# A graph network on one core: scatter and placing change roles, gather slots freed for an early start

## The diff under test

The scatter now takes the `dst` records, which carry the relation too, and place builds the `src` records, of one value for each edge where there were two: one one-hot row less for each column on VectorE, and one product less on TensorE. The `dst` rank stage comes first; the gate of the relations stands between the rank stages. Relation gathers are dealt out anew: 120 begin behind the scatter, 50 in the spread of the first attend pass, none ahead of the plain passes. The ring `RST` has a buffer of its own. The scratch of spread and scans leaves `G`, and ScalarE copies the rows of the first two groups of an attend pass ahead of the spread's work.

```diff
-REL_GAP = {1: (0, 65), 2: (65, 105), 3: (105, 145), 4: (145, 220)}
-REL_SPREAD = {1: (220, 290), 2: (290, 360), 3: (360, T)}
+REL_EARLY = 60
+REL_FRONT = 120
+REL_GAP = {4: (170, 220), 5: (280, 310), 6: (370, 390)}
+REL_SPREAD = {0: (120, 170), 1: (220, 280), 2: (310, 370), 3: (390, T)}
+ORDERS = ("dst", "src")
...
-        RST = early[:, 0:RS * (D + 1)].rearrange("p (q d) -> p q d", d=D + 1)
+        RST = sb("RST", [P, RS, D + 1])
...
-        PRD = G_flat[:, 0:3 * U * B * H].rearrange("p (k n) -> p k n", k=3)
-        SEG = [G_flat[0:CH, n * 4 * 4 * P:(n + 1) * 4 * 4 * P].rearrange("p (h n) -> p h n", h=H) for n in range(2)]
-        CAR = [G_flat[:, n * 4 * T:(n + 1) * 4 * T].rearrange("p (h t) -> p h t", h=H) for n in range(2)]
+        PRD = Hh[:, 2560:2560 + 3 * U * B * H].rearrange("p (k n) -> p k n", k=3)
+        SEG = [Hh[0:CH, n * 4 * 4 * P:(n + 1) * 4 * 4 * P].rearrange("p (h n) -> p h n", h=H) for n in range(2)]
+        CAR = [OHA[:, n * 3 * T:(n + 1) * 3 * T].rearrange("p (h t) -> p h t", h=3) for n in range(2)]
...
+        def relation_stores(eng, first, last):
+            for t in range(first, last):
+                q = t % RS
+                eng.wait_ge(rel_got[q], 16 * (t // RS + 1))
+                eng.dma_start(rel_rows[t, :, :], RST[:, q, :]).then_inc(rel_put[q], 16)
...
             for s_, turns in zip(s_sorted, STAGE_TURNS):
                 sp.wait_ge(s_, 16 * SC_U * turns)
+            sp.dma_start(rec["dst"][:, 0:T * 4], records.rearrange("(p t) f -> p (t f)", p=P)).then_inc(s_rec, 16)
             sp.wait_ge(s_rused, 1 + 2 * SC_TURNS)
             sp.dma_start(X3[:, 0:B - 1, :], x[0:(B - 1) * P, :].rearrange("(b p) d -> p b d", p=P)).then_inc(s_loadx, 16)
-            sp.dma_start(rec["src"][:, 0:T * 4], records.rearrange("(p t) f -> p (t f)", p=P)).then_inc(s_rec, 16)
...
+            relation_stores(sp, REL_EARLY, REL_FRONT)
             for n, o in enumerate(("src", "dst")):
                 sp.wait_ge(s_low, n + 1)
                 sp.dma_start(low_rows[o].rearrange("(c t) e -> t c e", t=CH),
...
             pool.wait_ge(s_rec, 16)
+            pool.wait_ge(s_relst, 16)
+            relation_gathers(0, REL_FRONT)
...
-                if heads == H:
+                if kind == "attend":
                     relation_gathers(*REL_SPREAD[before(n, "attend")])
...
                     for k in range(VC):
-                        for part in range(2):
-                            ins = nc.tensor.matmul(ps[:, 1 + part, 0:T], V_lane[g][0:EP, k, part, :], V_tile[g][0:EP, k, :],
-                                                   start=first and k == 0, stop=last and k == VC - 1)
+                        ins = nc.tensor.matmul(ps[:, 1, 0:T], V_lane[g][0:EP, k, :], V_tile[g][0:EP, k, :],
+                                               start=first and k == 0, stop=last and k == VC - 1)
...
+            def first_rows(n):
+                if PASSES[n][1] == "dst":
+                    act.wait_ge(s_rec, 16)
+                else:
+                    act.wait_ge(s_placed, 1)
+                if n:
+                    act.wait_ge(s_rows, n * (GROUPS + 1))
+                gather_rows(n, 0, 0, 0)
+                gather_rows(n, 0, 1, 1)
...
-                    gather_rows(i, g + 1, 1 - g)
                     if kind == "attend":
                         look_ahead(i, g + 1, 1 - g)
+                    if not last:
+                        gather_rows(n, i, g + 2, g)
...
+            relation_stores(act, 0, REL_EARLY)
...
                 elif step[0] == "spread":
                     l = step[1]
+                    first_rows(l + 3 if l else 0)
+                    relation_stores(act, *REL_SPREAD[l])
...
                 def one_hots(k, g, st, col):
-                    v.tensor_scalar(V_tile[g][0:EP, k, :], V_iota[0:EP, :], V_st[st][:, 2, col:col + 1], None, ALU.is_equal)
-                    v.tensor_scalar(V_lane[g][0:EP, k, 0, :], V_iota[0:EP, 0:P], V_st[st][:, 3, col:col + 1],
-                                    V_st[st][:, 0, col:col + 1], ALU.is_equal, ALU.mult)
-                    return v.tensor_scalar(V_lane[g][0:EP, k, 1, :], V_iota[0:EP, 0:P], V_st[st][:, 3, col:col + 1],
-                                           V_st[st][:, 1, col:col + 1], ALU.is_equal, ALU.mult)
+                    v.tensor_scalar(V_tile[g][0:EP, k, :], V_iota[0:EP, :], V_st[st][:, 1, col:col + 1], None, ALU.is_equal)
+                    return v.tensor_scalar(V_lane[g][0:EP, k, :], V_iota[0:EP, 0:P], V_st[st][:, 2, col:col + 1],
+                                           V_st[st][:, 0, col:col + 1], ALU.is_equal, ALU.mult)
...
-            rank(0, "src")
-            rank(1, "dst")
+            rank(0, "dst")
+            gate()
+            rank(1, "src")
             place()
```

More of the change, by code:

```diff
@@ L72 @@
 RS = 6
-REL_GAP = {1: (0, 65), 2: (65, 105), 3: (105, 145), 4: (145, 220)}
-REL_SPREAD = {1: (220, 290), 2: (290, 360), 3: (360, T)}
+REL_EARLY = 60
[3 more added lines that the diff above has]
+ORDERS = ("dst", "src")
+MIDDLE = N // 2
 PRODUCTS = ["w_layer", "w_in", "ws0", "ws1", "ws2", "w_out", "w1", "w2", "wn", "msg", "upd"]
@@ L145, in gnn_program @@
         rel_rows = nc.dram_tensor("relation_rows", (T, P, D + 1), F32).ap()
-        records = nc.dram_tensor("records_src", (P * T, 4), I32).ap()
+        records = nc.dram_tensor("records_dst", (P * T, 4), I32).ap()
         X = sb("X", [P, B * D])
@@ L260, in gnn_program @@
         G_flat = G[:, :, :].rearrange("p u d -> p (u d)")
-        PRD = G_flat[:, 0:3 * U * B * H].rearrange("p (k n) -> p k n", k=3)
-        SEG = [G_flat[0:CH, n * 4 * 4 * P:(n + 1) * 4 * 4 * P].rearrange("p (h n) -> p h n", h=H) for n in range(2)]
-        CAR = [G_flat[:, n * 4 * T:(n + 1) * 4 * T].rearrange("p (h t) -> p h t", h=H) for n in range(2)]
+        PRD = Hh[:, 2560:2560 + 3 * U * B * H].rearrange("p (k n) -> p k n", k=3)
+        SEG = [Hh[0:CH, n * 4 * 4 * P:(n + 1) * 4 * 4 * P].rearrange("p (h n) -> p h n", h=H) for n in range(2)]
+        CAR = [OHA[:, n * 3 * T:(n + 1) * 3 * T].rearrange("p (h t) -> p h t", h=3) for n in range(2)]
+        assert SPU * U * P // 2 <= 2560 and 2560 + 3 * U * B * H <= 5900 and 6 * T <= 3 * U * P
         R_key, R_prod = (HY[0:EP, n * EC:(n + 1) * EC] for n in range(2))
@@ L282, in gnn_program @@
         assert R_at + 9000 <= 2 * B * D
-        V4 = A[0:EP, 9 * EC:13 * EC].rearrange("p (f c) -> p f c", f=4)
-        V_st = [HY[0:EP, n * 4 * SC_U:(n + 1) * 4 * SC_U].rearrange("p (f c) -> p f c", f=4) for n in range(2)]
+        V4 = A[0:EP, 9 * EC:12 * EC].rearrange("p (f c) -> p f c", f=3)
+        V_st = [HY[0:EP, n * 3 * SC_U:(n + 1) * 3 * SC_U].rearrange("p (f c) -> p f c", f=3) for n in range(2)]
         V_at = 8 * SC_U + 24
@@ L289, in gnn_program @@
                   for n in range(2)]
-        V_lane = [HY[:, 5000 + n * VC * P:5000 + (n + 1) * VC * P].bitcast(F16).rearrange("p (c s n) -> p c s n", s=2, n=P)
+        V_lane = [HY[:, 5000 + n * VC * P:5000 + n * VC * P + VC * P // 2].bitcast(F16).rearrange("p (c n) -> p c n", n=P)
                   for n in range(2)]
@@ L296, in gnn_program @@
         V_s = HY[:, 0:T]
-        V_n = [HY[:, n * T:(n + 1) * T].bitcast(I32) for n in range(1, 6)]
         V_x = [HY[:, n * T:(n + 1) * T] for n in range(6, 10)]
@@ L330, in gnn_program @@
         s_sorted = [sem(f"sorted{k}") for k in range(2)]
-        s_rec, s_placed = sem("records_loaded"), sem("dst_records_placed")
+        s_rec, s_placed = sem("dst_records_loaded"), sem("src_records_placed")
         s_vst, s_vhot, s_vps, s_vsum, s_vsum_ps = (sem(n) for n in (
@@ L336, in gnn_program @@
         s_ohc = sem("bf16_rows_ready")
+        s_gatein = sem("gate_inputs_loaded")
         s_rhot, s_rturn, s_rcopy, s_rpre, s_rlook, s_rtaken, s_rused = (sem(n) for n in (
@@ L375, in gnn_program @@
         R4 = A[0:EP, 13 * EC:13 * EC + 4 * (D + 1)].rearrange("p (q d) -> p q d", d=D + 1)
-        R4t = A[0:EP, 0:4 * D].rearrange("p (q d) -> p q d", d=D)
+        R4t = G_flat[0:EP, 2700:2700 + 4 * D].rearrange("p (q d) -> p q d", d=D)
         assert 13 * EC + 4 * (D + 1) <= B * W
@@ L384, in load_blocks @@
             return regs
-        RAW_LOADS = 2 + len(VECS) + 3 + 1
+        RAW_LOADS = 2 + len(VECS)
         block = ctx.enter_context(nc.Block())
+        def relation_stores(eng, first, last):
[3 more added lines that the diff above has]
+                eng.dma_start(rel_rows[t, :, :], RST[:, q, :]).then_inc(rel_put[q], 16)
         @block.sync
@@ L415, in _ @@
             sp.dma_start(X3[0:LAST, B - 1, :], x[(B - 1) * P:N, :]).then_inc(s_loadx, 16)
-            for n, o in enumerate(("src", "dst")):
+            for n in range(3):
+                sp.dma_start(sc[:, n:n + 1], scalars[n].partition_broadcast(P)).then_inc(s_gatein, 16)
+            sp.dma_start(gw[:, :], gate_w.partition_broadcast(P)).then_inc(s_gatein, 16)
+            for n, o in enumerate(ORDERS):
                 sp.wait_ge(s_keyr, n + 1)
@@ L421, in _ @@
```

(141 more changed lines are left out.)

14 lines of the change are left out of this document (2 added, 12 removed).

## What the kernel has to compute

```python
x = layernorm(x + L0(x, src, dst))                # attention, one head, summed over src
x = layernorm(x + L1(x, src, dst))                # three convolutions, summed over dst
x = layernorm(x + L2(x, src, dst))                # three attentions, four heads, summed over dst
x = layernorm(x + L3(x, src, dst, edge_type))     # message x relation row, summed over dst
# attention (L0):  v = leaky_relu(a1[row] + a2[col]); ev = exp(v - segment_max(v, row)[row])
#                  out = segment_sum(ev / segment_sum(ev, row)[row] * h[col], row)
# L3 message:      m = (h[src] * relation_emb[edge_type]) @ K + b;  m *= sigmoid(relation_emb[edge_type] @ gate_w + gate_b)
```

## The kernel as it stood

| | |
|---|---|
| time, median of 3 runs | 7411.44 us (7408.57 to 7412.45) |
| profiled execution: its own time / span | 7405.41 us / 7403.4 us |
| busy: DVE / POOL / PE / ACT | 74% / 61% / 59% / 13% of the span |
| chain that ended last, largest line | GpSimd's node gathers (L555), 32% |
| chain, time in "issue" | 25% |

### One profiled run, no edit

The page is one execution under the profiler, slowest core; times in us unless marked ns, Lnnn a source line. Parts: engine busy times, 40 slices in busy tenths (PEclk is TensorE's granted clock), DMA queues, the critical chain, the costliest instruction groups (busy, mean ns, idle before and its releaser), DMA issues.

```text
span 7403.4 us, 103717 instructions
## 1 busy us (share of the span) xinstructions
PE 4392.8 (59%) x26483; PEld 3042.8 (41%) x26483; DVE 5476.2 (74%) x13911; ACT 985.7 (13%) x1650; POOL 4495.6 (61%) x4446
## 2 busy tenths in 40 slices
PE   3425454577567747756774667655777456744554
PEld 2425322445444434434443544434444444423333
DVE  8999998788744464455446888889888888886665
ACT  0102000122210010001001022210222012210001
POOL 3888600377767767776777447742777337736771
PEclk9999997677766666656666778876887778866777
DMA  2213201333533343344336723345334633326662
GB/s 77 85 37 92 58 0 36 114 105 105 127 115 105 105 121 105 105 106 122 105 105 136 196 74 105 105 105 130 105 105 103 163 90 105 105 56 197 206 205 55
DMA packets 406561, 791.02 MB, mean 107 GB/s; under 512 B 94123, under 2 KB 245108, under 8 KB 400244
## 3 DMA queue, kind: packets, MB, share of 16 engines
q0 software_dynamic: 203680, 521.09, 27.0%
q1 hardware_dynamic: 171134, 240.19, 10.7%
q10 hardware_dynamic: 31680, 28.96, 1.2%
HBM read 699.21 MB, written 90.24 MB: 107 GB/s over the span
## 4 chain that ended last, share of the span: by engine, by line
POOL 32%; DVE 26%; issue 25%; PE 8%; DMA 6%; DVEq 1%; ACT 1%; POOLq 0%; ACTq 0%
POOL G L555 32%; DMA G<-node_table,rows 3%; DVE HY L1098 3%; PE ps L760 3%; DMA G<-node_table_scaled,rows 2%; DVE G L1499 2%; PE ps L812 1%; PE ps L809 1%; DVE HY L1159 1%; DVE HY L1487 1%; DVE HY L1156 1%; DVE HY L1157 1%; DVE acc L1376 1%; DVE OHK L1484 1%; PE ps L752 1%
## 5 line engine op out<-in xcount | busy, mean ns | idle before, releaser
L555 POOL DMA_INDIRECT G<-node_table,rows x3080 | 2912.7, 946 | 1813.0 <-issue 901.0
L1376 DVE TENSOR_TENSOR acc<-acc,ps 128x256 f32 (+2 forms) x3520 | 1489.8, 423 | 1061.3 <-PE ps L809 887.5
L812 PE MATMUL ps<-HY,OHA 128*128 128x264 f32 (+1 forms) x4400 | 1632.3, 517 | 924.7 <-DVE HY L1365 567.0
L812 PEld LDWEIGHTS ps<-HY,OHA 128*128 128x128 f32 x4400 | 998.8, 247 | 1362.4 <-DVE HY L1365 757.8
L809 PE MATMUL ps<-G,OHA 128*128 128x256 f32 x2640 | 1202.2, 604 | 518.3 <-DMA G<-node_table,rows 475.7
L809 PEld LDWEIGHTS ps<-G,OHA 128*128 128x128 f32 x2640 | 701.4, 293 | 1018.1 <-DVE acc L1376 642.1
L1365 DVE TENSOR_TENSOR HY<-G,ps 128x512 f32<-128x512 f32 x880 | 603.2, 686 | 264.0 <-DMA G<-node_table,rows 238.4
L571 POOL DMA_INDIRECT early<-relation_table,rec_dst x440 | 514.1, 1168 | 438.0 <-DMA relation_rows<-early 345.8
L534 POOL DMA_INDIRECT records_src<-stage,idx x425 | 610.7, 1437 | 143.8 <-issue 121.9
L555 POOL DMA_INDIRECT G<-node_table_scaled,rows x440 | 430.7, 979 | 245.2 <-issue 124.5
L693 PE MATMUL ps<-parts_a,HY 128*128 128x100 bf16 (+1 forms) x5280 | 336.5, 234 | 293.9 <-DVE HY L1487 293.9
(11 more groups left out here) (388 smaller groups left out, 5574.0 us busy)
## 6 DMA issues: line engine op xcount, KB each, us to landing
HY<-relation_rows SPq DMA_DIRECT2D x55, 1028.0 KB, 5.9
G<-node_table,rows POOLq DMA_INDIRECT x3080, 2.8
OHA<-peer_low_rows_dst SPq DMA_DIRECT2D x165, 256.0 KB, 4.9
relation_rows<-early SPq DMA_DIRECT2D x220, 128.5 KB, 3.6
relation_rows<-early ACTq DMA_DIRECT2D x220, 128.5 KB, 5.3
X<-key_rows_src SPq DMA_DIRECT2D x25, 1037.6 KB
X<-key_rows_dst SPq DMA_DIRECT2D x25, 1037.6 KB
node_table<-HY SPq DMA_DIRECT2D x7, 3200.0 KB, 13.7
```

What stands on the lines that cost most here:

```text
L555: pool.indirect_dma_start(out=d_(k), out_offset=None, in_=t_, in_offset=bass.IndirectOffsetOnAxis(ap=rows[:, k, c_:c_ + 1], axis=0)).then_ ...
L812: last = nc.tensor.matmul(ps[:, bank, 0:w], OH[:, s, :], M[:, s, 0:w], start=True, stop=True)
L1376: v.tensor_tensor(part, part, ps[:, k % BANKS, 0:w], ALU.add).then_inc(s_psfree, 1)
```

## On the chip

Run time went down by 1.5%.

The changed kernel took 7296.46 us (median of four runs, 7293.51 to 7299.61) where the kernel before took 7410.0 us (median of four as well): a ratio of 0.9848, 95% interval 0.9835 to 0.986, 113.5 us less.

The account below looks back on a forecast made before the run. VectorE was taken to bound place, GpSimd's gathers the attend and plain passes. Terms -94 - 8 - 15 + 5 + 8 = -104 gave 7307 us, range 7275 to 7345.

Parts of the forecast that it names:

- The sign: Whole kernel: faster by over 0.2%, chance 0.93; within 0.2%, 0.03; slower by over 0.2%, 0.04.
- The dropped lane row of place: In place, VectorE drops one of two lane rows per column: 425 x 0.22, about 94 us saved, all on the chain.
- the halved products of TensorE: In place, TensorE loses half its products but waits for VectorE there; no gain of their own was counted.
- The packing and unpacking of two values: Integer work that packs and unpacks two values goes away: 8 us saved, an estimate.
- The gate's move: Moving the gate, like swapping the orders, leaves the same work on VectorE: 0 us.
- The early start of sixteen node gathers: Attend passes: third group waits for first group's slots, starts about 3.5 us earlier, not 20; four passes give 15 us.
- 5 us of waiting for the 120 relation gathers: Behind the scatter: moved gathers, nearer 1.7 us each, could delay stores ahead of the first product's low rows: 5 us cost.
- 8 us of slower row loads in the first spread: First spread: 50 relation tiles now share the DMA engines, slowing row loads: 8 us cost.
- The strongest way to the other side: VectorE's dense half-precision rows hold relation gathers at 3 us; front ends at 1265, kernel 7450 us; slower: chance 0.04.

## Afterwards

### Why the prediction was right, and where its terms were off

The forecast was 7307 us, 7275 to 7345, faster; 7296.46 us was measured. The sign and the main cause hold; of the smaller terms, one gain was sized too large, and two costs were charged that did not come.

**The dropped lane row of place, forecast at 94 us, is the main cause of the measured gain: 90.4 us in the two traces.** The forecast took the 0.22 us between the starts of the two lane rows, times 425. Place's columns fell from 302.2 to 211.8 us. The distances behind the 425 dropped rows add up to 95.1 us in the trace before; 4.8 of them were lost again, as those behind the row of 440 elements grew from 105.1 to 109.9 us, and why they did was not tested. With this row alone written again, and nothing else undone, place took 303.0 us and the kernel 7393.08 us, against 7296.46 with the change and 7410.0 before. That the halved products of TensorE would not matter held too: with them alone put back, the kernel took 7301.07 us and place 214.5 us.

The Trainium skill ("VectorE: DVE Perf Modes", section "The TRN2 errata") says that operations on SBUF sources are slower than specified by a fixed latency for each instruction and not by a factor, which many small operations pay each time. The trace agrees that most of a short row's time does not go with its length: of two kinds of rows with one scalar operand behind place's columns, one of 440 elements starts 0.24 us before the next row and one of 128 elements 0.16 us.

**The packing and unpacking of two values, forecast to save 8 us, saved 7.7 us by the two traces**: 2.9 ahead of the columns and 4.8 behind them. No run put this work back alone. The gate's move was taken as nothing and gave nothing, 6.1 us before and 6.5 after.

**The early start of sixteen node gathers, two groups of eight, ahead of each attend pass, forecast at 12 to 18 us in all and not at 20 for each pass, was right in its mechanism and too large.** In the first four-headed pass the gathers ran ahead of the scans and GpSimd then idled 118.75 us, because the third group needs the slots of the first. The third group started 18.8 us after a four-headed pass began, 21.0 before: 2.2 us, where the forecast had 3.5. Its 3.5 us are more than the whole 3.04 us that the trace before has from the copy of the third group's rows (4339.48) to its first gather (4342.52). But GpSimd needs 0.95 us from the copy to the gather, and the copy came only 0.14 us sooner after the start of the pass (17.86 against 18.00): 3.04 - 0.95 + 0.14 is 2.2. In the first attend pass the third group came 3.9 us earlier; there the row copy no longer stands behind a clearing of the sums that keeps ScalarE 5.69 us. These starts add up to 10.4 us (3.9, 2.2, 2.2 and 2.1). With the early start alone undone, the attend passes took 11.8 us longer and the kernel 16.1 us. With only eight early gathers for each pass, the passes took the same time as with sixteen.

**Two costs were charged and did not come: 5 us of waiting for the 120 relation gathers that now begin behind the scatter, and 8 us of slower row loads in the first spread.** The 120 gathers ran at 1.46 us a tile and not at 1.7, let alone at the mean of 2.16, which holds the idle time between stretches; the last of them started at 1079.71, the last store ahead of the first product's low rows was issued by 1083.84, and these rows were ready only at 1100.65. The first spread took 111.7 us after and 111.9 before, at a DMA share of 0.81 instead of 0.47: VectorE was busy 93.4 of 112 us in it, 93.2 before, and its waits for row loads come to 0.5 us. The step that failed is that moved transfers, and a higher share of busy DMA engines, were read as a delay of the chain.

The strongest way to the other side, relation gathers held at 3 us by VectorE's dense half-precision rows, did not occur: place kept its 0.50 us a column and the gathers their 1.46 us. (In that case the forecast let the gathers end at 1265; 897 for the end of the scatter and 120 gathers of 3 us make 1257, which changes no conclusion.) Such a hold does happen beside long operations with two tensor inputs. In the scores behind the first product, a relation gather that takes 0.95 us elsewhere took 7.38 us beside a multiplication of VectorE of 6.83 us, and the next ones took 0.95 us beside a reduction of 6.82 us, which has one tensor input, as these rows of the timeline of the kernel after show:

```profile
1171.21 6.83 DVE L1607 TENSOR_TENSOR HY<-HY,early 128x6400 f32<-128x6400 f32 x1
1171.47 7.38 POOL L582 DMA_INDIRECT RST<-relation_table,rec_dst  x1 [0.30 <-issue]
1178.07 6.82 DVE L1609 TENSOR_REDUCE EDM<-HY 128x25 f32<-128x6400 f32 x1
1179.16 0.95 POOL L582 DMA_INDIRECT RST<-relation_table,rec_dst  x1 [0.30 <-issue]
```

All six relation gathers of that trace that took over 5 us stood beside such a two-input operation of 6.83 us. The Trainium skill ("SBUF — State Buffer", section "SBUF: two separate sides") describes the port pair that VectorE and GpSimd share as a lock held for a whole instruction. The trace agrees with 7.38 us beside 6.83 us. That rows of 0.22 us would give such a lock back soon is a reading that no run tested; measured is that the 120 gathers, most of them beside place's rows, took 0.98 us on average.

By the traces the forecast's terms come to 90.4 + 7.7 + 10.4 = 108.5 us of gain and no cost, and the spans differ by 106.7. That the forecast's 94 + 8 + 15 - 13 = 104 came out so close is in part luck: gains that were too large by 8.5 us met 13 us of costs that never came.

### What to carry to other kernels

Price a prefetch by what its follower waits for, not by the work that is begun early: here sixteen gathers of 1.25 us went off the chain in each pass and 2.2 us came back, since the next group waited for slots that only the consumer's first group frees, and with eight early gathers the passes took the same time. In a loop of many short rows on the pacing engine, one row less is worth its distance of starts times the turns, here 95 us, less what the rows that stay lose, here 5 us. Moved transfers cost nothing here, where their engine was idle and another engine paced the loads beside them; compare the finish times with the deadline before a cost is charged for a busy share.

### What the runs showed of the hardware that was not expected

The granted clock of TensorE in the same 190 us of place differed between kernels that VectorE paces. With one product a column it was 0.71, a mix of the two levels, and 383 products kept the engine busy for 126 us. The changed kernel's views by windows of two short stretches, and five products from each in its timeline, tell the levels apart (columns of the windows: the stretch, busy time and count of PE, PEld, DVE, ACT and POOL, granted clock, DMA share, GB/s):

```profile
984.00:996.00 12.00, 9.33 (x24) 2.75 (x24) 12.00 (x55) 0.00 (x0) 7.53 (x9) 0.50 0.74 178
1008.00:1017.00 9.00, 3.82 (x18) 1.30 (x16) 9.00 (x42) 0.00 (x0) 5.32 (x6) 1.00 0.76 181
```

```profile
985.20 2.02 PE L655 MATMUL ps<-HY 125*128 125x440 f16 x5 [0.86 <-DVE HY L1181]
...
1009.86 1.10 PE L655 MATMUL ps<-HY 125*128 125x440 f16 x5 [1.35 <-DVE HY L1181]
```

Five products took 2.02 us at 0.50, the 1.2 GHz level, and 1.10 us at 1.00, the 2.4 GHz level. With two products a column the stretch of 190 us was at 1.00: 538 products took 109 us in the kernel before, and 763 took 155 us with the second product put back in the changed kernel. With one product but VectorE's lane row put back, the view says 1.00 too, and the products do not bear it out:

```profile
870.00:1060.00 190.00, 107.64 (x269) 31.22 (x268) 190.00 (x854) 1.28 (x1) 131.59 (x126) 1.00 0.67 164
```

```profile
941.85 2.02 PE L657 MATMUL ps<-HY 125*128 125x440 f16 x5 [1.51 <-DVE HY L1185]
```

Five take 2.02 us there, and none of the stretch's 269 records is under 546 ns: they ran at the pace of the 1.2 GHz level throughout. The first record of the clock in that trace is at 1168.4 us, so its 1.00 in place is not a measurement; a granted clock is to be held against the pace of the products. None of it cost time, since TensorE waited for VectorE at either level; what settles the level here was not tried.

A row of 128 half-precision elements with two scalar operands, a comparison and a multiplication, starts 0.22 us before the next, one with a single scalar and the comparison alone 0.16 us. The second scalar and the second operation together cost about 0.06 us, over a third of what the row costs without them; no run tells the two apart.
